# Third head group's score rows by DMA, and VectorE for the second batch's high halves and value copies, in an eight-core attention and FFN kernel

## The chip, the cores and the metric

The kernel runs on the 8 cores of one Trainium2 chip. Every core runs the same program on its own two sequences of 512 tokens. The metric is the device time of the slowest core in microseconds (us), as the median of three runs. A profile is one further execution, recorded on the slowest core.

## The reference

Sixteen sequences of 512 tokens with 128 features go through four layers, each a residual around a LayerNorm:

```
x = x + hash_attention(layernorm(x))     # 16 heads of 8, queries = keys, an additive mask
x = x + ffn(layernorm(x))
x = x + causal_attention(layernorm(x))   # one head of 128
x = x + ffn(layernorm(x))

hash_attention: qk = x @ qk_w.T + qk_b;  v = x @ v_w.T + v_b;  scores = qk . qk / sqrt(8)
    mask: 0 where the query's hash bit equals the key's, else -10000
    query's bit: (qk / |qk|) . hash_a[:8] >= 0
    key's bit: from qk scaled by 0.75 / the head's longest row, and from its squared norm
ffn:  xr, xk = mixes of x and x of the token before;  sigmoid(xr W_r) * (relu(xk W_k)^2 W_v)
```

## The kernel before

**Two plans.** A bound on the scores chooses at run time between a fast plan, which takes exponentials without a row maximum, and a general one. The inputs here take the fast plan, and all that follows is about it.

**Order of the work.** Each engine's work is written out by hand as a list of steps: `TENSOR_ORDER`, `VECTOR_ORDER`, `SCALAR_ORDER` and `POOL_ORDER`, lines 115 to 178. Engines meet only through semaphores, so an engine stands still when the next step of its own list waits, whatever stands behind that step. The order of TensorE's list also gives PSUM banks to steps in turn. In a step's name the first number is a batch, a piece, a unit or a quad (four heads, 256 queries, 256 keys), and F1 and F2 are the two FFNs.

**Preparation (`pre_...`).** A batch (sequence) is normalised and turned (`pre_norm`, `pre_xn`, `pre_turn`). `pre_proj` gives 256 times the query/key projection, and it is split into two fp16 numbers: `hi` (ScalarE, line 1033) and `lo`, the rest (VectorE, line 1173). The score matmuls contract 32 rows per head: `k16` holds for each head the rows hi, hi, lo, lo, and `q16` holds hi, lo, hi, lo. There are two ways to get them. **By selection:** TensorE multiplies `hi` and `lo` with 0/1 matrices (`pre_sel`, lines 738 and 739), ScalarE copies the result into `k16` (line 1048), and VectorE shuffles that into `q16` (line 1181). **By DMA:** SyncE's `fetch` (lines 1457 to 1471) writes `hi` and `lo` to DRAM three times and reads them back per group of four heads, two transfers a group. The table `SELECTS` (line 263) names what comes by selection: groups 0, 1 and 2 of batch 0. `FETCHED` (line 264) names the rest: group 3 of batch 0 and all four of batch 1. `pre_v` multiplies by the value weights and by the hash columns. VectorE reads the hash part out (line 1209), and ScalarE copies the values into `vd` (line 1054). `pre_sq`, `pre_n2`, `pre_long`, `pre_len` and `pre_bits` give the key's bits and, from `vd`, the value operand `v_aug` (lines 620 to 632).

**The attention stage.** There are 32 quads. `pair:n.0` and `pair:n.1` are two heads each: four score matmuls into one of two PSUM buffers (line 797), and one exponential of 128x1024 by ScalarE (line 1061). A pair may be written when the exponential two before it is done. `pv:n.0` and `pv:n.1` are the value products of half a quad, four matmuls each with 32 columns of `v_aug` as weights (line 815). After two groups of heads a sum of value products is complete: `evac` copies it to SBUF on VectorE (line 1235), `comb` turns it (line 828), and VectorE chooses by the query's bit, divides and adds it to `x_all`. Between quads TensorE's list has the steps of the next layers as soon as their units are ready: `f_turn`, `f_k`, `f_r`, `f_v` for an FFN, `c_turn`, `c_q`, `c_v`, `c_score`, `c_pturn`, `c_pv` for the causal attention. `fill` is a matmul on zeros that nobody reads.

**The tail.** Behind the last value product (`pv:31.1`) come the last group's `comb:7`, the rest of F1, the causal attention, F2 and the stores, for five units of 256, 256, 256, 128 and 128 tokens (units 0 and 1 are batch 0). Copies out of PSUM that either engine can do (`xt`, `relu`, `sq`, `add`, `cx`, `cq`, `cv`, `pt`) are given to an engine by the list in which they stand.

In the profile each matmul on fp32 operands is recorded twice, so half a quad's value products are x8 records, while a pair's score matmuls (fp16) are x4.

## Time and profile before

| | us |
|---|---|
| median of 3 runs | 116.51 (116.39 to 116.53) |
| profiled execution, its own time | 116.12 |
| its span, first to last instruction, slowest core | 114.3 |
| spans of the eight cores | 113.8 to 114.3 |
| mean granted TensorE clock, eight cores | 0.991 to 1.000 |

The span begins with the first instruction of the slowest core and ends with its last one, here SyncE's wait for the stores. The 1.8 us between span and time lie around it. Engines are named as in the profile: PE is TensorE's matmul part and PEld its weight loads, DVE is VectorE, ACT is ScalarE, POOL is GpSimd, SPq is SyncE's issuing of DMAs.

### The profile page before, as it was taken

What the parts mean: (1) busy time and instruction counts of PE and PEld (TensorE: products, weight loads), DVE (VectorE), ACT (ScalarE), POOL (GpSimd) and SP (SyncE); (2) the same over time, 40 slices, a digit from 0 to 9 for tenths busy, and PEclk for the clock granted to TensorE, in tenths of its full rate; (3) what the DMA queues carried; (4) which work ended last, traced back from release to release, by engine and by line L of the source; (5) the groups of instructions that cost most, each with busy time, mean ns of one, the idle gap of its engine ahead of it and who ended that gap; (6) DMA issues with size and microseconds to landing.
All of it is one profiled execution on the core that took longest, in us unless ns stands there. A gap on an engine that the chain in (4) does not pass through costs nothing.

```text
span 114.3 us, 3214 instructions; the slowest of 8 cores (113.8 to 114.3 us)
## 1 busy us (share of the span) xinstructions
PE 106.7 (93%) x1114; PEld 61.1 (53%) x1114; DVE 82.4 (72%) x329; ACT 88.7 (78%) x152; POOL 26.6 (23%) x47
## 2 busy tenths in 40 slices
PE   5989999999999999999999999999999999999930
PEld 2346565453243533543446464665586897688920
DVE  2666898603028449989656998989899889999940
ACT  4226999989999899899998999699644975585720
POOL 7556600000000003290013402000533056303100
PEclk9999999999999999999999999999999999999997
DMA  2895630146720000000000000000000000000140
GB/s 63 183 141 169 213 90 8 64 165 110 195 67 9 0 0 0 6 0 0 6 0 0 9 0 0 6 0 0 0 6 0 0 3 9 0 0 0 49 137 18
DMA packets 4852, 4.93 MB, mean 43 GB/s; under 512 B 480, under 2 KB 4576, under 8 KB 4832
## 3 DMA queue, kind: packets, MB, share of 16 engines
q1 hardware_dynamic: 4832, 4.68, 15.9%
q8 instruction: 10, 0.16, 0.7%
q14 instruction: 10, 0.08, 0.3%
HBM read 2.84 MB, written 1.84 MB: 41 GB/s over the span
## 4 chain that ended last, share of the span: by engine, by line
PE 82%; ACT 6%; DVE 3%; issue 3%; DMA 2%; POOL 1%; ACTq 0%; DVEq 0%
PE banks L815 26%; PE banks L797 15%; PE banks L902 4%; PE banks L917 4%; PE banks L828 4%; PE banks L710 4%; PE banks L866 4%; ACT e_buf L1061 4%; PE banks L844 3%; PE banks L859 3%; PE banks L721 2%; DMA x_all<-x 2%; PE banks L909 2%; PE banks L886 2%; PE banks L728 1%
## 5 line engine op out<-in xcount | busy, mean ns | idle before, releaser
L1061 ACT ACTIVATE e_buf<-banks 128x1024 f32<-128x1024 f32 x64 | 61.5, 1044 | 4.0 <-PE banks L797 3.7
L815 PE MATMUL banks<-e_buf,v_aug 128*32 128x256 f32 x512 | 35.1, 386 | 0.0
L606 POOL TENSOR_TENSOR rstd<-mean_var,minus_half 128x2 f32<-128x2 f32 (+2 forms) x18 | 12.7, 704 | 43.2 <-DVE mean_var L1093 43.1
L797 PE MATMUL banks<-rows 32*128 32x256 f16 x256 | 21.8, 273 | 0.3
L815 PEld LDWEIGHTS banks<-e_buf,v_aug 128*32 128x32 f32 x512 | 12.8, 109 | 12.3 <-issue 6.8
L797 PEld LDWEIGHTS banks<-rows 32*128 32x128 f16 x256 | 6.7, 92 | 19.1 <-ACT e_buf L1061 13.8
L613 DVE TENSOR_SCALAR xn<-x_all,mean_var,rstd 128x128 f32<-128x128 f32 x32 | 10.7, 372 | 1.2 <-POOL rstd L606 1.1
L1235 DVE COPY u_sb<-banks 128x512 f32<-128x512 f32 x8 | 5.5, 691 | 5.2 <-PE banks L815 5.1
L630 POOL TENSOR_TENSOR v_aug<-vd,v_aug 128x256 f32<-128x256 f32 x2 | 1.7, 882 | 30.4 <-DVE v_aug L1126 30.4
L1086 DVE BATCH_NORM_STATS2 stats<-x_all 128x6 f32<-128x128 f32 x32 | 7.8, 282 | 1.1 <-DMA x_all<-x 0.9
L710 PE MATMUL banks<-ident,xn 128*128 128x128 f32 x32 | 6.7, 294 | 0.3 <-DVE xn L613 0.2
L902 PE MATMUL banks<-xT_b,qb 128*128 128x128 f32 (+3 forms) x16 | 5.9, 454 | 0.2 <-ACT qb L1007 0.2
L1520 PE MATMUL banks<-warm 128*128 128x512 bf16 x11 | 4.8, 585 | 1.2 <-DVE warm L1539 1.2
L1072 ACT ACTIVATE prob<-prob,exp_bias 128x128 f32<-128x128 f32 (+3 forms) x8 | 4.5, 568 | 1.7 <-DVE exp_bias L1345 1.7
L917 PE MATMUL banks<-vb,probT 128*128 128x128 f32 x40 | 5.7, 276 | 0.0
L866 PE MATMUL banks<-w_vf,act_k 128*128 128x128 f32 x32 | 5.3, 283 | 0.0
L710 PEld LDWEIGHTS banks<-ident,xn 128*128 128x128 f32 x32 | 3.9, 144 | 2.6 <-issue 1.4
L917 PEld LDWEIGHTS banks<-vb,probT 128*128 128x128 f32 x40 | 5.1, 191 | 0.3 <-issue 0.3
L828 PE MATMUL banks<-ident,u_sb 128*128 128x128 f32 x32 | 5.1, 280 | 0.2 <-DVE u_sb L1235 0.2
L1316 DVE SCALAR_TENSOR_TENSOR gated<-gate,banks 128x256 f32<-128x256 f32 (+1 forms) x10 | 3.6, 359 | 2.2 <-PE banks L866 1.9
L721 PE MATMUL banks<-warm 128*128 128x512 bf16 x13 | 4.9, 379 | 0.0
L1013 ACT COPY probT<-banks 128x128 f32<-128x128 f32 (+3 forms) x8 | 3.3, 430 | 2.0 <-PE banks L909 2.0
(153 smaller groups left out, 177.6 us busy)
## 6 DMA issues: line engine op xcount, KB each, us to landing
rows<-halves_dram SPq DMA_DIRECT2D x10, 128.0 KB, 3.9
halves_dram<-hi SPq DMA_DIRECT2D x2, 256.0 KB, 2.4
...
```

The costliest lines, as they stand in the source:

```text
L606: nc.gpsimd.tensor_tensor(rstd[:, N.i, b, tiles], mean_var[:, N.i, b, tiles, 1], minus_half[:, 0:len(ts)], ALU.pow).then_inc(N.pow_ready, 1)
L613: last = nc.vector.tensor_scalar(xn[:, N.i % 3, b, t, :], x_all[:, b, t, :], mean_var[:, N.i, b, t, 0:1], rstd[:, N.i, b, t:t + 1], ALU.su ...
L710: last = nc.tensor.transpose(to[:, n * P:(n + 1) * P], xn[:, N.i % 3, b, t, :], ident[:])
L721: nc.tensor.matmul(free_bank(pe, plan, step), warm[:, 0:P], warm[:], start=True, stop=True)
L797: last = nc.tensor.matmul(s_buf[pair][:, h, r * u.width:(r + 1) * u.width], k16[own, u.b, q, (kt0 + r) * P:(kt0 + r + 1) * P], q16[own, u. ...
L815: last = nc.tensor.matmul(to[32 * h:32 * h + 32, at * u.width:(at + 1) * u.width], v_aug[:, u.b, kt, q * HQ + h, :], e_buf[:, n % E_BUFS, ...
L828: last = nc.tensor.transpose(to[:, at:at + P], u_sb[:, g % 2, of:of + P], ident[:])
L866: last = nc.tensor.matmul(to[:, n * P:(n + 1) * P], act_k[:, u.b, t * P:(t + 1) * P], w_vf[:], start=True, stop=True)
L902: nc.tensor.matmul(to[:, 0:(t + 1) * P], qb[:, u.b, t * P:(t + 1) * P], xT_b[:, u.b, 0:(t + 1) * P], start=True, stop=True).then_inc(CA.sc ...
L917: last = nc.tensor.matmul(to[:, 0:D], probT[:, t, n * P:(n + 1) * P], vb[:, u.b, n, 1:VB], start=(n == 0), stop=(n == t))
L1061: nc.scalar.activation(e_buf[:, n % E_BUFS, 2 * pair:2 * pair + 2, :], s_buf[pair], ACT.Exp, scale=SCALE_A / SPLIT ** 2).then_inc(HA.exp_d ...
L1086: ch.inc(nc.vector.bn_stats(stats[:, N.i, b, t, 0:6], x_all[:, b, t, :]))
```

## The change

It has three parts.

1. Group 2 of batch 0 moves from `SELECTS` to `FETCHED`. `pre_sel:3` is gone from all three lists, its selection matrices are no longer loaded, and `fetch` issues two more transfers for batch 0 (group 2 ahead of group 3).
2. For the third piece (batch 1) `hi` is computed by VectorE in `pre_proj:2`, and batch 1's values are copied to `vd` by VectorE in `pre_v:1`. ScalarE skips both.
3. All four lists are written anew.

The tables and functions:

```diff
@@ -260,8 +261,8 @@
 
 PIECES = [Piece(0, 0, 2), Piece(0, 2, 2), Piece(1, 0, 4)]
 
-SELECTS = [(0, 0, 0, 2), (0, 0, 2, 2), (0, 1, 0, 4), (0, 2, 0, 4)]
-FETCHED = [(0, 3)] + [(1, q) for q in range(NQ)]
+SELECTS = [(0, 0, 0, 2), (0, 0, 2, 2), (0, 1, 0, 4)]
+FETCHED = [(0, 2), (0, 3)] + [(1, q) for q in range(NQ)]
 
 
 def group_of(n):
@@ -1027,6 +1028,8 @@
                         nc.scalar.copy(xT_a[:, piece.b, piece.cols], bank_of(plan, step)[:, 0:piece.width]).then_inc(xT_at(p)[0], 1)
                 elif name == "pre_proj":
                     p, piece = step[1], PIECES[step[1]]
+                    if p == 2:
+                        continue
                     if p == 0:
                         act.wait_ge(w_256_ready, 1)
                     act.wait_ge(HA.qk_summed, p + 1)
@@ -1049,6 +1052,8 @@
                 elif name == "pre_v":
 
                     b = step[1]
+                    if b > 0:
+                        continue
                     for k in range(2):
                         act.wait_ge(HA.dots_ready, 2 * b + k + 1)
                         nc.scalar.copy(vd[:, b, 2 * k:2 * k + 2, :],
@@ -1169,6 +1174,11 @@
                         nc.vector.tensor_copy(xT_a[:, piece.b, piece.cols], bank_of(plan, step)[:, 0:piece.width]).then_inc(xT_at(p)[0], 1)
                 elif name == "pre_proj":
                     p, piece = step[1], PIECES[step[1]]
+                    if p == 2:
+                        dve.wait_ge(HA.hi_ready, p)
+                        dve.wait_ge(HA.qk_summed, p + 1)
+                        nc.vector.tensor_scalar(hi[:, piece.b, piece.cols], bank_of(plan, step)[:, 0:piece.width], b_256[:], None,
+                                                ALU.add).then_inc(HA.hi_ready, 1)
                     dve.wait_ge(HA.hi_ready, p + 1)
                     nc.vector.scalar_tensor_tensor(lo[:, piece.b, piece.cols], bank_of(plan, step)[:, 0:piece.width], b_256[:],
                                                    hi[:, piece.b, piece.cols], ALU.add, ALU.subtract).then_inc(HA.lo_ready, 1)
@@ -1210,6 +1220,10 @@
                                                 bank_of(plan, step, k)[:, 0:2 * VD].rearrange("p (t n) -> p t n", t=2)[:, :, D:VD],
                                                 attn_in[:, ATTN_VB + D:ATTN_VB + VD].unsqueeze(1).broadcast_to((P, 2, HEADS)),
                                                 ALU.add).then_inc(HA.dots_ready, 1)
+                        if b > 0:
+                            dve.wait_ge(HA.v_ready, 2 * b + k)
+                            nc.vector.tensor_copy(vd[:, b, 2 * k:2 * k + 2, :],
+                                                  bank_of(plan, step, k)[:, 0:2 * VD].rearrange("p (t n) -> p t n", t=2)[:, :, 0:D]).then_inc(HA.v_ready, 1)
                 elif name == "pre_dot":
                     b = step[1]
                     dve.wait_ge(HA.dots_ready, 2 * (b + 1))
@@ -1450,7 +1464,6 @@
             load_x(1)
             load_select(1)
             sp.dma_start(weights_in[:, BOUND_W:BOUND_W + ATTN_W], w_attn).then_inc(attn_loaded, 16)
-            load_select(2)
             load_x(2)
             sp.dma_start(rest_in[:], w_rest).then_inc(rest_loaded, 16)
 
```

The lists are not shown as text. What they do at three places is shown as the order of instructions. Behind the last value product each list changes as follows. VectorE's has `sq:F1.2`, `f_v:F1.2`, `add:F1.2`, `c_norm:2`, `c_aggr:2`, `pt:0.0`, `relu:F2.3` and `sq:F2.4` in addition, and no longer `cx:1`, `add:F1.3` and `add:F2.1`. TensorE's has `f_k:F1.2`, `f_r:F1.2` and `f_v:F1.2` in addition, and one `fill` less. Between `pair:5.0` and `pv:31.1`, TensorE's list has these uninterrupted pieces:

| | before | changed |
|---|---|---|
| pieces of one pair, of two pairs | 30, 12 | 30, 12 |
| pieces of value products, halves in them | 34, 57 | 31, 59 |
| pieces of other steps | 13 | 11 |
| value halves ahead of `pair:5.0` | 7 | 5 |

**VectorE, batch 1's preparation.** `L623` (changed kernel: `L624`) makes the first batch's `v_aug`. Before:

```order
L623 TENSOR_TENSOR v_aug<-vd,v_aug 128x32x2x8 x2
L1209 TENSOR_TENSOR dots<-banks,weights_in 128x32 x2
L1173 SCALAR_TENSOR_TENSOR lo<-banks,b,hi 128x512
L1191 TENSOR_REDUCE n_longest<-banks 128x16
L1192 COPY n<-banks 128x64
L1235 COPY u_sb<-banks 128x512
```

In the changed kernel:

```order
L624 TENSOR_TENSOR v_aug<-vd,v_aug 128x32x2x8 x2
L1219 TENSOR_TENSOR dots<-banks,weights_in 128x32
L1225 COPY vd<-banks 128x256
L1219 TENSOR_TENSOR dots<-banks,weights_in 128x32
L1225 COPY vd<-banks 128x256
L1180 TENSOR_SCALAR hi<-banks,b 128x512
L1183 SCALAR_TENSOR_TENSOR lo<-banks,b,hi 128x512
L1249 COPY u_sb<-banks 128x512
```

The two copies of `vd` and the `hi` of 512 columns now stand on VectorE between batch 0's value operand and `lo`.

**ScalarE, from the first piece's squares to the second batch.** `L1061` (changed: `L1066`) is the exponential of a pair. Before:

```order
L1039 ACTIVATE qk_sq<-banks,b 128x256
L1046 CAST rows<-banks 128x2x256
L1033 ACTIVATE hi<-banks,b 128x256
L1039 ACTIVATE qk_sq<-banks,b 128x256
L1054 COPY vd<-banks 128x256 x2
L1061 ACTIVATE e_buf<-banks 128x1024
L1048 CAST rows<-banks 128x256
L1048 CAST rows<-banks 128x512
L1061 ACTIVATE e_buf<-banks 128x1024
L1048 CAST rows<-banks 128x512
L1061 ACTIVATE e_buf<-banks 128x1024 x6
L1033 ACTIVATE hi<-banks,b 128x512
L1061 ACTIVATE e_buf<-banks 128x1024
```

In the changed kernel:

```order
L1042 ACTIVATE qk_sq<-banks,b 128x256
L1036 ACTIVATE hi<-banks,b 128x256
L1049 CAST rows<-banks 128x2x256
L1042 ACTIVATE qk_sq<-banks,b 128x256
L1051 CAST rows<-banks 128x256
L1059 COPY vd<-banks 128x256 x2
L1066 ACTIVATE e_buf<-banks 128x1024
L1051 CAST rows<-banks 128x512
L1066 ACTIVATE e_buf<-banks 128x1024 x9
L1042 ACTIVATE qk_sq<-banks,b 128x512
L1066 ACTIVATE e_buf<-banks 128x1024 x31
```

The cast of 512 columns for group 2, the `hi` of 512 columns and the second two `vd` copies are gone. The first exponential now stands behind the cast of the second piece.

**VectorE, from the last copy of a value sum to its addition.** `L1272` (changed: `L1286`) adds the last group of heads to `x_all`. Before:

```order
L1235 COPY u_sb<-banks 128x512
L997 COPY xT_b<-banks 128x256
L613 TENSOR_SCALAR xn<-x_all,mean_var,rstd 128x128 x2
L1249 SCALAR_TENSOR_TENSOR w_sel<-banks,hq 128x16 x2
L1253 TENSOR_TENSOR parts<-banks,w_sel 128x288
L1350 RECIPROCAL sums_rec<-sums 128x1
L1257 TENSOR_TENSOR total<-parts 128x144
L1261 RECIPROCAL ctx_rec<-total 128x16
L1357 SCALAR_TENSOR_TENSOR x_all<-banks,sums_rec,x_all 128x128
L1265 TENSOR_TENSOR ctx_sb<-total,ctx_rec 128x128
L1328 TENSOR_SCALAR key_bias<-vb,form_bias 128x2
L1272 TENSOR_TENSOR x_all<-x_all,ctx_sb 128x2x64
```

In the changed kernel:

```order
L1249 COPY u_sb<-banks 128x512
L1014 COPY probT<-banks 128x128
L983 TENSOR_TENSOR act_k<-act_k 128x256
L1263 SCALAR_TENSOR_TENSOR w_sel<-banks,hq 128x16 x2
L1267 TENSOR_TENSOR parts<-banks,w_sel 128x288
L1271 TENSOR_TENSOR total<-parts 128x144
L1330 SCALAR_TENSOR_TENSOR gated<-gate,banks 128x256
L1275 RECIPROCAL ctx_rec<-total 128x16
L991 TENSOR_TENSOR x_all<-x_all,gated 128x256
L1279 TENSOR_TENSOR ctx_sb<-total,ctx_rec 128x128
L1091 BN_STATS stats<-x_all 128x6 x2
L1286 TENSOR_TENSOR x_all<-x_all,ctx_sb 128x2x64
```

The square (`L983`), the gated product (`L1330`) and the addition (`L991`) of F1's unit 2, and the statistics of the causal norm's unit 2, now stand ahead of the last addition. Three steps of the causal attention (`L1350`, `L1357`, `L1328` before) went behind it.

**TensorE, the same place.** Before:

```order
L815 MATMUL banks<-e_buf,v_aug 32x256 x12
L797 MATMUL banks<-rows 128x256 x4
L815 MATMUL banks<-e_buf,v_aug 32x256 x20
L710 MATMUL banks<-ident,xn 128x128 x2
L909 MATMUL banks<-ident,prob 128x128 x3
L828 MATMUL banks<-ident,u_sb 128x128 x4
L721 MATMUL banks<-warm 128x512
L917 MATMUL banks<-vb,probT 128x128
L886 MATMUL banks<-xT_b,rest_in 128x256
L894 MATMUL banks<-rest_in,xT_b 128x129 x2
L917 MATMUL banks<-vb,probT 128x128 x2
```

In the changed kernel:

```order
L816 MATMUL banks<-e_buf,v_aug 32x256 x24
L845 MATMUL banks<-mix_k,rest_in 128x256
L910 MATMUL banks<-ident,prob 128x128
L711 MATMUL banks<-ident,xn 128x128 x2
L829 MATMUL banks<-ident,u_sb 128x128 x4
L860 MATMUL banks<-rest_in,mix_r 128x128 x2
L867 MATMUL banks<-w_vf,act_k 128x128 x2
L910 MATMUL banks<-ident,prob 128x128 x2
L918 MATMUL banks<-vb,probT 128x128
```

F1's three products of unit 2 (`L845`, `L860`, `L867`) now stand behind the last value products.

## Rows read from the trace of the kernel before

**Rows 1.** The page: busy time (share, instructions), and the chain that ended last.

```profile
PE 106.7 (93%) x1114; PEld 61.1 (53%) x1114; DVE 82.4 (72%) x329; ACT 88.7 (78%) x152; POOL 26.6 (23%) x47
...
PE 82%; ACT 6%; DVE 3%; issue 3%; DMA 2%; POOL 1%; ACTq 0%; DVEq 0%
```

**Rows 2.** Busy time by stretch: us, then PE, PEld, DVE, ACT, POOL, clock, DMA share.

```profile
24.20:82.44 58.24, 57.98 (x765) 27.33 (x762) 40.47 (x145) 53.71 (x64) 9.28 (x13) 1.00 0.09 20
82.44:110.35 27.91, 26.72 (x183) 22.20 (x182) 25.98 (x112) 17.63 (x59) 8.45 (x15) 1.00 0.06 17
```

**Rows 3.** The chain in order of time, attention stage: start us, us, what.

```profile
20.58 0.64 PE banks L815 x8
...
24.27 0.34 PE banks L797 x8
...
46.11 0.44 PE banks L828 x4
46.55 0.32 PE banks L797 x4
46.87 1.00 PE banks L815 x16
...
50.69 0.59 PE banks L828 x4
...
51.81 0.57 PE banks L815 x8
...
82.44 0.70 DVE u_sb L1235
```

**Rows 4.** The chain again, FFN products for one unit, and value products of two.

```profile
74.43 0.43 PE banks L844 x2
...
76.63 0.45 PE banks L859 x4
77.08 0.89 PE banks L866 x8
```

**Rows 5.** ScalarE's largest group between 24.20 and 82.44: busy us, mean ns, idle before.

```profile
L1061 ACT ACTIVATE e_buf<-banks 128x1024 f32<-128x1024 f32 x54 | 51.4, 1038 | 3.8 <-PE banks L797 3.6
```

**Rows 6.** ScalarE's timeline, start of the exponentials: start us, us, instruction.

```profile
11.83 1.05 ACT L1061 ACTIVATE e_buf<-banks 128x1024 f32<-128x1024 f32 x1
...
14.39 0.64 ACT L1048 CAST rows<-banks 128x512 f16<-128x512 f32 x1
14.86 3.86 ACT L1061 ACTIVATE e_buf<-banks 128x1024 f32<-128x1024 f32 x4
...
20.69 0.69 ACT L1033 ACTIVATE hi<-banks,b 128x512 f16<-128x512 f32 x1
21.26 1.04 ACT L1061 ACTIVATE e_buf<-banks 128x1024 f32<-128x1024 f32 x1
22.16 0.67 ACT L1054 COPY vd<-banks 128x256 f32<-128x256 f32 x2
22.68 1.08 ACT L1061 ACTIVATE e_buf<-banks 128x1024 f32<-128x1024 f32 x1
```

**Rows 7.** VectorE's timeline, the same stretch.

```profile
11.10 0.86 DVE L1086 BATCH_NORM_STATS2 stats<-x_all 128x6 f32<-128x128 f32 x4
12.00 0.40 DVE L1093 BATCH_NORM_AGGREGATE mean_var<-stats 128x2 f32<-128x9 f32 x4
...
15.41 0.68 DVE L1181 STREAM_SHUFFLE rows<-rows 128x512 f16<-128x512 f16 x1
16.01 0.27 DVE L1196 TENSOR_REDUCE head_longest<-banks 16x1 f32<-16x128 f32 x1
```

**Rows 8.** VectorE's timeline, the square of one FFN unit of 256 tokens.

```profile
76.46 0.42 DVE L982 TENSOR_TENSOR act_k<-act_k 128x256 f32<-128x256 f32 x1
```

**Rows 9.** SyncE's timeline, batch 0's fetch; and the time to landing of all ten.

```profile
14.00 1.24 SPq L1471 DMA_DIRECT2D rows<-halves_dram  x2
...
DMA to landing us min/median/max: 2.5/3.9/4.5
```

More of the change, by code:

```diff
@@ L121 @@
-pv:8.0 pair:11.0 pv:8.1 pv:9.0 pair:11.1 pv:9.1 pair:12.0 store:2 comb:1 pv:10.0 pair:12.1 pair:13.0 pre_len:1 pv:10.1
-pv:11.0 pair:13.1 pv:11.1 pair:14.0 pv:12.0 pair:14.1 pv:12.1 pv:13.0 pair:15.0 pair:15.1 pv:13.1 pv:14.0 pair:16.0
-fill:3 comb:2 evac:2 pair:16.1 pv:14.1 pv:15.0 evac:3 pair:17.0 pair:17.1 pv:15.1 pv:16.0 pair:18.0 pv:16.1 pair:18.1
-comb:3 f_turn:F1.0 pair:19.0 pv:17.0 pair:19.1 pv:17.1 pair:20.0 pv:18.0 evac:4 pair:20.1 pv:18.1 pair:21.0 f_r:F1.0
-f_k:F1.0 pair:21.1 pv:19.0 pv:19.1 pair:22.0 pair:22.1 pv:20.0 pv:20.1 pv:21.0 pair:23.0 f_v:F1.0 comb:4 pair:23.1
@@ L126 @@
-pair:24.0 pv:21.1 pv:22.0 evac:5 pv:22.1 pair:24.1 pv:23.0 pair:25.0 pv:23.1 f_turn:F1.1 c_turn:0 pair:25.1 pair:26.0
-comb:5 c_q:0 c_v:0 pv:24.0 pair:26.1 pair:27.0 pv:24.1 pv:25.0 pv:25.1 pv:26.0 pair:27.1 pair:28.0 f_k:F1.1 f_turn:F1.2
-pv:26.1 pv:27.0 pv:27.1 pair:28.1 evac:6 pair:29.0 c_score:0.0 f_r:F1.1 f_k:F1.2 c_score:0.1 pair:29.1 pair:30.0 comb:6
-f_r:F1.2 f_v:F1.1 f_v:F1.2 pair:30.1 pair:31.0 pv:28.0 pv:28.1 pv:29.0 pair:31.1 pv:29.1 pv:30.0 pv:30.1 pv:31.0
-pv:31.1 c_turn:1 c_pturn:0.0 c_pturn:0.1 comb:7 fill:4 c_pv:0.0 c_q:1 c_v:1 c_pv:0.1 c_turn:2 c_score:1.2 fill:5
@@ L131 @@
-c_score:1.3 c_q:2 c_v:2 f_turn:F1.3 c_pturn:1.2 c_score:2.0 f_turn:F1.4 c_score:2.1 evac:7 f_k:F1.3 f_k:F1.4 f_r:F1.3
-f_r:F1.4 f_v:F1.3 c_pturn:1.3 c_pturn:2.0 f_v:F1.4 c_pv:1.2 c_pturn:2.1 c_pv:1.3 f_turn:F2.0 c_turn:3 c_pv:2.0 c_pv:2.1
-c_q:3 fill:6 c_v:3 c_turn:4 c_score:3.2 c_q:4 store:3 fill:7 c_v:4 c_score:4.3 c_pturn:3.2 fill:8 f_k:F2.0 f_turn:F2.1
-c_pv:3.2 f_r:F2.0 fill:9 f_turn:F2.2 c_pturn:4.3 fill:10 f_k:F2.1 fill:11 c_pv:4.3 store:4 f_r:F2.1 f_turn:F2.3
-f_v:F2.0 f_k:F2.2 f_r:F2.2 f_v:F2.1 f_r:F2.3 f_turn:F2.4 f_k:F2.3 f_v:F2.2 f_k:F2.4 f_v:F2.3 f_r:F2.4 fill:12 f_v:F2.4
+pre_norm:0 pre_xn:0 pre_norm:1 pre_turn:0 pre_xn:1 pre_proj:0 pre_turn:1 fill:0 pre_proj:1 pre_sel:0 pre_v:0 pair:0.0
@@ new lines @@
+pair:13.1 pv:12.0 pv:12.1 pair:14.0 pre_len:1 comb:2 pair:14.1 pv:13.0 pair:15.0 pv:13.1 pair:15.1 pv:14.0 pair:16.0
+pv:14.1 pair:16.1 pv:15.0 pv:15.1 pair:17.0 pair:17.1 evac:2 pv:16.0 pv:16.1 pair:18.0 comb:3 evac:3 f_turn:F1.0
+pair:18.1 pv:17.0 pair:19.0 pv:17.1 evac:4 pv:18.0 pair:19.1 pair:20.0 f_k:F1.0 f_r:F1.0 pair:20.1 pv:18.1 pair:21.0
+pv:19.0 pv:19.1 pair:21.1 pv:20.0 pair:22.0 pv:20.1 pair:22.1 pv:21.0 pair:23.0 f_v:F1.0 f_turn:F1.1 store:1 comb:4
+pair:23.1 evac:5 pair:24.0 pv:21.1 store:2 pv:22.0 pv:22.1 pair:24.1 pv:23.0 pv:23.1 pair:25.0 pair:25.1 f_k:F1.1
@@ new lines @@
+comb:5 f_r:F1.1 c_turn:0 pair:26.0 pair:26.1 pv:24.0 pv:24.1 pair:27.0 c_q:0 f_v:F1.1 pair:27.1 c_v:0 c_score:0.0
+pair:28.0 pv:25.0 store:3 pv:25.1 pair:28.1 pair:29.0 pv:26.0 pv:26.1 pair:29.1 pv:27.0 pv:27.1 pair:30.0 evac:6
+f_turn:F1.2 c_score:0.1 comb:6 pair:30.1 pair:31.0 pv:28.0 pv:28.1 pair:31.1 evac:7 pv:29.0 pv:29.1 pv:30.0 pv:30.1
+pv:31.0 pv:31.1 f_k:F1.2 c_pturn:0.0 c_turn:1 comb:7 f_r:F1.2 f_v:F1.2 c_pturn:0.1 c_pv:0.0 c_q:1 fill:5 c_v:1
+c_score:1.2 c_pv:0.1 fill:6 fill:7 c_turn:2 f_turn:F1.3 c_score:1.3 c_q:2 c_v:2 f_k:F1.3 f_r:F1.3 c_score:2.0
@@ L136 @@
+f_turn:F1.4 store:4 c_pturn:1.2 f_v:F1.3 c_score:2.1 f_k:F1.4 f_r:F1.4 c_pturn:1.3 f_v:F1.4 c_pv:1.2 c_pturn:2.0
+f_turn:F2.0 fill:8 c_pturn:2.1 c_turn:3 c_pv:1.3 c_q:3 c_v:3 c_pv:2.0 c_pv:2.1 c_turn:4 c_score:3.2 c_q:4 f_k:F2.0
+c_v:4 c_score:4.3 c_pturn:3.2 f_turn:F2.1 f_r:F2.0 fill:9 c_pv:3.2 f_turn:F2.2 c_pturn:4.3 fill:10 fill:11 f_k:F2.1
+c_pv:4.3 f_r:F2.1 f_v:F2.0 f_turn:F2.3 f_r:F2.2 f_k:F2.2 f_v:F2.1 f_k:F2.3 f_r:F2.3 f_turn:F2.4 f_v:F2.2 f_k:F2.4
+f_v:F2.3 f_r:F2.4 f_v:F2.4 fill:12
 """
@@ new lines @@
+comb_rec:1 fold comb_ctx:1 comb_add:1 f_norm:F1.0 evac:2 pre_len:1 f_aggr:F1.0 comb:2 comb_total:2 pre_bits:1 f_xn:F1.0
+comb_rec:2 evac:3 comb_ctx:2 comb_add:2 xt:F1.0 f_step:F1.0 f_mix:F1.0 comb:3 relu:F1.0 comb_total:3 comb_rec:3
+comb_ctx:3 sq:F1.0 comb_add:3 f_norm:F1.1 evac:4 f_aggr:F1.1 f_xn:F1.1 f_v:F1.0 add:F1.0 comb:4 comb_total:4 c_norm:0
+comb_rec:4 f_step:F1.1 c_aggr:0 f_mix:F1.1 evac:5 c_xn:0 relu:F1.1 comb_ctx:4 comb_add:4 cx:0 sq:F1.1 comb:5
+comb_total:5 cq:0 f_v:F1.1 comb_rec:5 comb_ctx:5 comb_add:5 add:F1.1 cv:0 c_norm:1 c_bias:0 f_norm:F1.2 c_aggr:1
```

69 lines of the change are left out of this document (32 added, 37 removed).

## The prediction

> **What bounds the kernel now.** I read the page first, then the chain in order of time, then the busy times by stretch, then ScalarE's and VectorE's timelines around the places that the change touches.
>
> The page shows TensorE's matmul part busy for 93% of the span and ScalarE for 78%, and 82% of the chain that ended last lies on TensorE [rows 1]. By stretch [rows 2] there are two stages. In the attention stage, 24.20 to 82.44 us, TensorE has records in 57.98 of 58.24 us and ScalarE in 53.71. In the tail, 82.44 to 110.35 us, TensorE has 26.72 of 27.91 and VectorE 25.98: two engines are nearly full there. A busy matmul record can contain waiting, so I price TensorE's work piece by piece from the chain [rows 3, 4]:
>
> - a piece of one pair 0.32 us, of two pairs 0.34;
> - value products: one half 0.57, two halves 1.00, so 0.14 per piece and 0.43 per half;
> - a `comb` 0.44 in front of a pair and 0.59 elsewhere, so 0.15 per piece of other steps; `f_k` 0.43, `f_r` 0.45, `f_v` 0.45.
>
> Against the counts in the section on the change, the stage before comes to: pairs 30 x 0.32 + 12 x 0.34 = 13.7; value products 34 x 0.14 + 57 x 0.43 = 29.3; other steps about 11.0, priced in the same way, plus 13 x 0.15 = 13.0. That is 56.0 us. The chain needs 58.2 for it, from 24.27 to 82.44 [rows 3], so **TensorE works for 56.0 us and is held up for 2.2 us.** In the same stretch ScalarE is idle for 3.8 us, waiting for scores [rows 5]. The two hold each other up in turn, and TensorE has the larger sum.
>
> **The change, part by part, against the profiled execution (116.12 us; the median of the runs is 116.51).**
>
> *The start.* ScalarE loses the cast for group 2 (14.39 to 14.86, 0.47), the high half of 512 columns (20.69 to 21.26, 0.57) and two value copies (22.16 to 22.68, 0.52), start to start [rows 6]: 1.56 us. But VectorE's statistics and aggregation of the third piece, 11.10 to 12.40 [rows 7], now stand ahead of the hash sums for which ScalarE's first value copies wait, and the cast of the second piece went ahead of the first exponential. That exponential starts about 0.9 us later than at 11.83 (I bound this by 0.4 and 1.3: the cast alone, and the whole 1.30 of VectorE). Of 1.56, about 0.5 is left when the exponential of `pair:5.0` starts, because ScalarE then waits for `lo`. VectorE makes both halves behind the value operand: `hi`, for which the trace has no row on VectorE, costs about 0.70, by its PSUM copy of 512 columns into `u_sb` [rows 3] (bounds 0.57 and 0.75, ScalarE's figure and a margin), and two copies of 256 columns cost about 0.8. So batch 1's `lo` comes some 1.2 us later than before. Its rows are needed only at `pair:16.0`, over 15 us on; this costs nothing.
>
> *The value operand.* VectorE loses the shuffle of group 2 ahead of the head maximum (15.41 to 16.01, 0.60 [rows 7]). The casts and maxima ahead of it wait for a later ScalarE, so between 0 and 0.6 is left. I take 0.25, nearer to the low end, because that wait of 0.9 sits on the same chain. The first value product then starts at 20.3, not 20.58 [rows 3]. TensorE reaches `pair:5.0` after five halves and two pairs, 0.57 + 0.43 + 0.32 + 0.57 + 0.32 + 0.57 + 0.43 = 3.2 us on, at 23.5. The chain before reached it at 24.27. That is 0.77 earlier, with two halves (0.86) still to do, so this alone is worth nothing.
>
> *The DMA rows.* The first two transfers were issued at 14.00, and one lands after 3.9 us (at most 4.5) [rows 9]. Group 2's land by about 19, group 3's by about 20.5. `pair:4.0` reads group 2 at about 21.3. Nothing waits, with 2 us to spare. The two selection matmuls that disappear lay beside ScalarE's work and a `fill`. I count them as nothing.
>
> *TensorE's stage.* The same pairs; value products 31 x 0.14 + 59 x 0.43 = 29.7; others 11.0 - 1.33 (F1's `f_k`, `f_r`, `f_v` of unit 2, 0.43 + 0.45 + 0.45) + 0.3 for a `fill`, and 11 x 0.15, = 11.6. Sum 55.0. Started at 23.5 it ends at 78.5 without a hold-up. The 2.2 us of hold-ups have two bounds: 0, if ScalarE, lighter by 1.1 us more here (`cv:0` and `cq:0` to VectorE, about 0.5 by the value copies' price; the gate of F1's unit 2 and its waits into the tail, one copy `xt:F1.1` back), is never waited for; and 3.5, if VectorE's longer list adds to them. I take 2.3, since the strict alternation of one pair and one half remains. **The stage ends at 80.8, 1.6 us earlier.**
>
> *The tail.* It takes over those 1.33 us on TensorE and drops a `fill` (0.2). On VectorE it takes over a square (0.42 [rows 8]), a gated product and an addition of the same size, the statistics of two tiles (half of 0.86 and of 0.40 [rows 7], 0.63), a copy and two half-size steps (0.75 by the same rows), and gives up 1.1 us (one copy and two additions, to ScalarE and GpSimd): net 1.5 us, with a margin for hand-overs 1.7. VectorE's idle time in the tail is 27.91 - 25.98 = 1.9 us [rows 2], and it lies mostly near the end, so not all of it can take this work in. At the front of the tail I can follow it: the last addition to `x_all` waits for the square, the gated product, F1's addition and the statistics (1.7 us), and no longer for three steps of the causal attention (0.8). So the tail grows by 0.9 us; bounds 0 (all of it falls into idle time) and 1.7 (none does).
>
> Sum: -1.6 + 0.9 = -0.7. By the profiled execution 116.12 becomes 115.4; by the median of the runs **116.51 becomes 115.8**. A difference of 0.2%, 0.23 us, is about what a measurement of this kernel can tell from no change.
>
> **The rivals.**
>
> *A. ScalarE sets the pace of the stage, chance 0.12.* For it: TensorE's weight loads fill only 53% of the span, against ScalarE's 78% [rows 1], and the hold-ups of 2.2 us are waits for exponentials. Then the stage gets back all that ScalarE loses and has not lost again at the start, 0.5 + 1.1 us, and 0.8 of the hold-ups beside: 80.0, -2.4, and the tail fills idle time by half, +0.4. Sum -2.0: 114.5. Against it: ScalarE is idle for 3.8 us in the stage while it waits for TensorE [rows 5]. The Trainium skill (Perfetto Trace Analysis, Identifying the Most-Contended Engine) has a rule on this side: matmul busy time is a poor measure of how near TensorE is to its limit and weight-load time a better one, while occupancy is fair for ScalarE; by it ScalarE would be the engine to relieve. The trace's chain, 82% on TensorE, speaks against that rule here.
>
> *B. VectorE's queue decides, slower, chance 0.24.* Its list in the second half of the stage carries `cq:0`, `cv:0` and F1's addition of unit 0, each ahead of a copy for which TensorE waits (`evac:5`, `cx:0`, `cq:0`, `evac:6`). If each of these is late by 0.3 us or more, the stage gains 0.8 instead of 1.6, and the tail, where VectorE has no room early, takes the whole 1.7. Sum +0.9: 117.4. The point from which it decides: the tail, from the last value product to the last addition, is longer than 29.5 us (27.9 before). For it: 25.98 of 27.91 us busy. Against it: VectorE is busy for only 40.47 of 58.24 us in the stage [rows 2].
>
> *C. Nothing measurable, chance 0.15.* The stage's gain is real, but the work moved behind it (1.33 us on TensorE, 1.6 on VectorE) costs its full price: -1.6 + 1.6 = 0, 116.5.
>
> *D. The third group's rows come too late, chance 0.02.* They would have to land later than 21.3, that is 7.3 us after the issue. Each us more holds up `pair:4.0` and all behind it: up to +1, 117.5.
>
> The forecast itself has 0.47.
>
> **How the numbers follow.** The predicted time is the forecast's, 115.8. Its own bounds are 114.9 (hold-ups of 1.5, tail +0.8) and 116.6 (hold-ups of 3, tail +1.0). The range reaches to A on one side and to B on the other: 114.5 to 117.4. Faster by over 0.2%: A and most of the forecast, 0.12 + 0.43 = 0.55. Within 0.2%: C and a little of the forecast, 0.17. Slower: B, D and what is left, 0.28.
>
> **What would show it.** In the profile of the changed kernel: the first exponential near 12.7 and the one of `pair:5.0` near 24.2; the first value product near 20.3; no wait of the score matmuls for a DMA; the last value product ending near 80.8; ScalarE's idle time in the stage above 3.8 us; the last addition about 28.8 us after the last value product. The prediction is wrong if the stage ends after 82 or the tail is over 29.5 us long (B), if the stage ends before 79.5 (A), or if a pair of the third group waits for its rows (D).

## The result, and the profile after

The changed kernel takes **117.12 us** (median of 20 runs; the kernel before 116.47 in 20 runs beside them). The ratio is **1.0051, interval 1.0033 to 1.0069: slower by 0.5%**. Forecast were 115.8 and the range 114.5 to 117.4; the time lies in the range, on its slow side. The profiled execution took 117.33 us. Here and below, medians are over all runs, and ratios leave out the slow ones, in which a die ran at a lower clock or the time lay over 1.5% above the fastest run.

The first thing to look at is the list of cores:

```profile
core 0: 115.5 us, clock 0.998
core 1: 114.2 us, clock 1.000
core 2: 113.9 us, clock 0.994
core 3: 115.5 us, clock 1.000
...
core 5: 115.4 us, clock 0.987
```

Cores 0, 3 and 5 are late, and the metric is the slowest core. The three cores not shown have 114.4 and 114.5. Before, the eight cores lay between 113.8 and 114.3. So two questions must be kept apart: what the change does to a typical core, and why single cores fall behind it. Over all compared runs (18 after, 108 before) the median core went from 114.01 to 114.33 us, and the slowest core stands 0.88 us above the median one (standard error 0.10) where it stood 0.56 (0.03). Each is worth about 0.3 of the 0.6 us.

**A typical core.** Core 1, busy time by stretch: from the scores of `pair:5.0` to the last copy `u_sb`, and from there to the end of the last addition. Columns as in [rows 2].

```profile
23.03:81.05 58.02, 57.68 (x768) 27.55 (x769) 38.41 (x139) 53.17 (x61) 8.56 (x12) 1.00 0.12 30
81.05:110.80 29.75, 28.75 (x192) 23.14 (x192) 27.72 (x119) 18.63 (x61) 9.46 (x16) 1.00 0.04 15
```

The same core of the kernel before, its tail:

```profile
82.50:110.56 28.06, 26.88 (x183) 22.27 (x182) 26.02 (x112) 17.63 (x59) 8.43 (x15) 1.00 0.05 17
```

The stage ends 1.45 us earlier, the tail is 1.69 us longer. In the tail VectorE is busy for 1.70 us more, and **its idle time is what it was: 28.06 - 26.02 = 2.04 before, 29.75 - 27.72 = 2.03 after.** None of the work that was moved there went into a gap. TensorE's idle time is about the same too: 28.06 - 26.88 = 1.18 before, 29.75 - 28.75 = 1.00 after.

ScalarE's timeline at the start, core 1, against [rows 6]:

```profile
12.59 1.04 ACT L1066 ACTIVATE e_buf<-banks 128x1024 f32<-128x1024 f32 x1
...
13.97 4.90 ACT L1066 ACTIVATE e_buf<-banks 128x1024 f32<-128x1024 f32 x5
19.32 3.79 ACT L1066 ACTIVATE e_buf<-banks 128x1024 f32<-128x1024 f32 x4 [0.46 <-PE banks L798]
23.00 0.69 ACT L1042 ACTIVATE qk_sq<-banks,b 128x512 f32<-128x512 f32 x1
23.57 2.87 ACT L1066 ACTIVATE e_buf<-banks 128x1024 f32<-128x1024 f32 x3
```

The first exponential is at 12.59. Ten exponentials are made by 23.1, and 23.57 is the one of `pair:5.0`. The chain of waits on the same core, against [rows 3]:

```profile
19.74 1.07 PE banks L816 x16
20.81 0.32 PE banks L798 x4
...
40.44 0.20 ACT e_buf L1066
...
41.36 0.61 ACT e_buf L1066
...
46.78 1.11 ACT e_buf L1066
...
47.93 0.39 PE banks L798 x4
...
59.67 0.64 PE banks L867 x4
...
82.63 0.27 DVE w_sel L1263 x2
...
85.11 0.19 DVE x_all L1286
...
86.45 0.49 DVE xn L614 x2
...
87.07 0.56 PE banks L711 x3
```

The chain of the kernel before, core 1:

```profile
39.40 0.07 ACT e_buf L1061
...
43.03 1.06 ACT e_buf L1061
...
60.17 0.64 PE banks L866 x4
...
82.50 0.70 DVE u_sb L1235
...
83.34 0.63 PE banks L828 x4
```

Four things are to be seen. The first value product starts at 19.74. From 40.4 to 47.9 eight exponentials follow each other and TensorE waits for them; before, the chain has such a run of five, from 39.4 to 44.1. All the same, TensorE starts `f_v:F1.0`, with the same pairs, value halves and FFN steps behind it, at 59.67 instead of 60.17. And the tail begins with 4.5 us on VectorE, 82.6 to 87.1, where the chain before went over to TensorE at 83.3. The last addition to `x_all` in VectorE's timeline, before and after:

```profile
85.92 0.28 DVE L1272 TENSOR_TENSOR x_all<-x_all,ctx_sb 128x128 f32<-128x128 f32 x1
```

```profile
85.03 0.27 DVE L1286 TENSOR_TENSOR x_all<-x_all,ctx_sb 128x128 f32<-128x128 f32 x1
```

It starts 85.92 - 82.50 = 3.42 us behind the copy `u_sb` before, and 85.03 - 81.05 = 3.98 us behind it after.

**The late cores.** Core 0 waited for the second piece of `x`. Its VectorE timeline (first row), and core 1's:

```profile
6.92 0.49 DVE L1091 BATCH_NORM_STATS2 stats<-x_all 128x6 f32<-128x128 f32 x2 [1.28 <-DMA x_all<-x]
```

```profile
5.55 0.49 DVE L1091 BATCH_NORM_STATS2 stats<-x_all 128x6 f32<-128x128 f32 x2 [0.21 <-DMA x_all<-x]
```

Core 3 had its data at 5.25. Its TensorE was slow, as the timeline shows (core 3, then core 1, the same instructions):

```profile
6.42 1.06 PE L1533 MATMUL banks<-warm 128*128 128x512 bf16 x2
7.28 1.06 PE L729 MATMUL banks<-xT_a,w 128*128 128x256 f32 x2
```

```profile
5.80 0.59 PE L1533 MATMUL banks<-warm 128*128 128x512 bf16 x2
6.42 0.70 PE L729 MATMUL banks<-xT_a,w 128*128 128x256 f32 x2
```

Two filler products of 512 columns end after 1.06 us instead of 0.59, and the next pair starts 0.86 us on instead of 0.62. The profile gives 1.00 as the granted clock of the stretch on both cores. The durations alone point to the lower level, 1.2 GHz, on core 3, and to 2.4 on core 1; that is an inference. From 9.4 us on the two run alike, core 3 later by 1.1 to 1.25 us, and it stays so to the end: value product 20.97, last copy `u_sb` 82.30, last addition 111.60.

Core 5 is late in a third way. Its last addition starts at 110.26, earlier than core 1's at 110.51, but its last stores take longer. SyncE's timeline, core 5 and then core 1:

```profile
107.69 5.22 SPq L1494 DMA_DIRECT2D out<-x_all  x5
```

```profile
107.94 3.31 SPq L1494 DMA_DIRECT2D out<-x_all  x5
```

From the start of the last addition to the end of the span it has 5.1 us, the other seven cores 3.5 to 4.2, and the eight cores before 3.5 to 4.2.

### The profile page after: what moved, and what is told of

Its sections match the earlier page's. It is cut to its first block, busy times and chain, and to the rows that moved or that the text cites. A ratio compares the mean times of both kernels' runs of the same rounds, so it can differ in the third digit from the quotient of the medians.

```text
span 115.5 us, 3197 instructions; the slowest of 8 cores (113.9 to 115.5 us)
## 1 busy us (share of the span) xinstructions
PE 106.7 (92%) x1112; PEld 61.2 (53%) x1112; DVE 83.1 (72%) x331; ACT 87.4 (76%) x146; POOL 26.9 (23%) x48
## 4 chain that ended last, share of the span: by engine, by line
PE 67%; ACT 6%; DVE 5%; issue 3%; DVEq 0%; ACTq 0%
PE banks L816 23%; PE banks L798 13%; ACT e_buf L1066 6%; PE banks L867 4%; PE banks L903 4%; PE banks L918 3%; PE banks L845 3%; PE banks L829 3%; PE banks L711 3%; PE banks L860 2%; PE banks L910 2%; PE banks L895 1%; PE banks L887 1%; PE banks L722 1%; PE banks L753 1%
## 5 line engine op out<-in xcount | busy, mean ns | idle before, releaser
L1066 ACT ACTIVATE e_buf<-banks 128x1024 f32<-128x1024 f32 x64 | 61.3, 1036 | 4.0 <-PE banks L798 3.4
L798 PE MATMUL banks<-rows 32*128 32x256 f16 x256 | 22.4, 273 | 0.3 <-ACT e_buf L1066 0.2
L867 PE MATMUL banks<-w_vf,act_k 128*128 128x128 f32 x32 | 5.6, 289 | 0.1
L1533 PE MATMUL banks<-warm 128*128 128x512 bf16 x11 | 4.4, 539 | 1.2 <-DVE warm L1552 1.2
L1263 DVE SCALAR_TENSOR_TENSOR w_sel<-banks,hq 128x16 f32<-128x16 f32 x16 | 2.0, 169 | 4.7 <-PE banks L829 4.6
L1330 DVE SCALAR_TENSOR_TENSOR gated<-gate,banks 128x256 f32<-128x256 f32 (+1 forms) x10 | 3.7, 365 | 2.1 <-PE banks L867 2.0
L867 PEld LDWEIGHTS banks<-w_vf,act_k 128*128 128x128 f32 x32 | 4.4, 190 | 1.0 <-issue 0.7
L1072 ACT ACTIVATE gate<-banks 128x256 f32<-128x256 f32 (+1 forms) x10 | 3.3, 331 | 2.0 <-PE banks L860 1.6
```

What stands on the lines that cost most here:

```text
L798: last = nc.tensor.matmul(s_buf[pair][:, h, r * u.width:(r + 1) * u.width], k16[own, u.b, q, (kt0 + r) * P:(kt0 + r + 1) * P], q16[own, u. ...
L867: last = nc.tensor.matmul(to[:, n * P:(n + 1) * P], act_k[:, u.b, t * P:(t + 1) * P], w_vf[:], start=True, stop=True)
L1066: nc.scalar.activation(e_buf[:, n % E_BUFS, 2 * pair:2 * pair + 2, :], s_buf[pair], ACT.Exp, scale=SCALE_A / SPLIT ** 2).then_inc(HA.exp_d ...
```

## The experiments

All are timed in the same way, against the kernel before on the same chip. "Old orders" are those of the kernel before. For each I give the first value product, the start of the last `u_sb` (stage end) and the tail, start of that copy to start of the last addition, on a core that is not late. By this measure the kernel before has 20.6, 82.45 and 27.7, the changed one 19.7, 81.05 and 29.4. A core is called late when its span is over 0.8 us above the median core of its run: 0.18 a run before (19 in 108 runs), 0.67 after (12 in 18).

**e1_spare_load.** The load restored where it was removed.

```diff
             sp.dma_start(weights_in[:, BOUND_W:BOUND_W + ATTN_W], w_attn).then_inc(attn_loaded, 16)
+            sp.dma_start(select_in[:, SEL_QS + 1:SEL_QS + 2], select[:, SEL_QS + 1:SEL_QS + 2]).then_inc(spare_loaded, 16)
             load_x(2)
```

> The changed kernel with one 64 KB load put back where the third selection matrix was loaded (between w_attn and the third piece of x); nothing reads it. Theory T2 (the start decides: without this load the later loads follow closer and one core of the eight is late with its second piece of x or its weights): the spread of the cores shrinks, the slowest core is at most 0.5 us above the median core, and the time falls to about 116.4. Theory T1 (the typical core decides: the work moved behind the stage costs its full price, the spread is chance): nothing changes, 117.1 +/- 0.2, slowest core again about 1 us above the median core.

117.05 us, ratio 1.0051 (1.0026 to 1.0077). Late cores 2 in 11 runs, slowest above median 0.68, but the median core at 114.62. There are fewer late cores than in the changed kernel (0.18 a run, not 0.67), as T2 expected, but the time did not move, while the median core is 0.3 us slower, for a reason that no trace here shows.

**e2_dve_halves_only.** The kernel before with the hunks of `pre_proj` and `pre_v`, nothing else.

> The kernel before with only the second batch's high halves and value copies moved to VectorE, old orders. ScalarE loses 1.1 us of work ahead of its exponentials of pairs 4 and 5, where TensorE had two value halves in hand. T1: at most 0.3 us faster or no change, 116.2 to 116.6; the stage ends at most 0.5 us earlier than 82.4, the tail is 27.7 as before. Rival (VectorE's queue decides, the added 1.5 us on VectorE delays the value operand or the evacuations): slower, 116.8 to 117.5, first value product after 20.8.

116.60 us, 1.0014 (0.9992 to 1.0036). Stage end 82.65, 0.2 us later than before, tail 27.75. This part alone brings nothing.

**e3_third_fetched_only.** The kernel before with the other part.

```diff
-SEL_QS = 3
+SEL_QS = 2
-SELECTS = [(0, 0, 0, 2), (0, 0, 2, 2), (0, 1, 0, 4), (0, 2, 0, 4)]
+SELECTS = [(0, 0, 0, 2), (0, 0, 2, 2), (0, 1, 0, 4)]
-FETCHED = [(0, 3)] + [(1, q) for q in range(NQ)]
+FETCHED = [(0, 2), (0, 3)] + [(1, q) for q in range(NQ)]
-            load_select(2)
```

> The kernel before with only the third head group's rows fetched by DMA, old orders less its selection step. ScalarE loses a cast of 0.47 us ahead of the exponential of pair 1.0, VectorE a shuffle of 0.60 ahead of the value operand. T1: the first value product comes 0.3 to 0.9 us earlier, the stage ends 0.3 to 0.8 earlier, the tail stays 27.7: 115.8 to 116.3, if the typical core decides. T2 (load order): this kernel lacks the load too, so its slowest core is 1 us above its median core, and the time is 116.5 to 117.0 although the median core is faster.

116.60 us, 1.0003 (0.9975 to 1.0032). First value product 20.5, stage end 82.35, tail 27.6: a tenth earlier, less than the low end of what was expected.

**e4_both_old_orders.** Both parts, `pre_sel:3` taken out of the old orders.

> Both parts of the change together, with the orders of the kernel before. T1 (the new orders, not the two parts, cost the tail its 1.7 us): the stage ends 0.5 to 1.2 us earlier than before with the tail at 27.7 to 28: 115.3 to 116.0. Rival (the parts themselves bring nothing, the stage's gain came from moving F1's unit 2 out of it): 116.3 to 116.6, stage end 82.2 or later. T2 adds about 0.6 to either by one late core.

117.45 us, 1.0024 (0.9987 to 1.0061). The median is high because in five of its twelve runs the slowest core had a granted clock of 0.964 to 0.985 over the span; the ratio is without these. Stage end 82.4, tail 27.6. So the parts alone bring nothing, and the rival was right: what the stage gained came with the new orders.

**e5_new_start.** Both parts; new orders up to `pair:5.1` on TensorE and ScalarE and up to `evac:0` on VectorE, then the old ones.

```diff
 pre_proj:2 pair:2.1 pre_v:1 pair:3.0 pair:3.1 pv:0.0 evac:0 pv:0.1 pair:4.0 pv:1.0 pair:4.1 pv:1.1 pv:2.0 pair:5.0
-pair:5.1 pv:2.1 pv:3.0 pv:3.1 pair:6.0 pre_n2:1 pair:6.1 pair:7.0 pv:4.0 pv:4.1 pair:7.1 comb:0 pre_long:1 pair:8.0
+pair:5.1 store:1 pv:2.1 pv:3.0 pre_n2:1 pair:6.0 pv:3.1 pv:4.0 pair:6.1 pv:4.1 pair:7.0 pv:5.0 pair:7.1
```

> Both parts of the change and its new orders up to the exponential of pair 5.1 (TensorE, VectorE up to the copy evac:0), then the orders of the kernel before. Theory T1 (the new start brings 0.7 to 0.9 us at the first value product, the moved work in the tail costs more than it): first value product near 19.8, the tail is 27.7 as before; if the start's gain lives to the end of the stage, it ends near 81.7 and the time is 115.7 to 115.9. Rival (the gain of the start is lost in the stage, since ScalarE's exponentials set the pace there): stage ends at 82.3 to 82.5, 116.4. A wider spread of the cores from the new start would add 0.3.

**116.04 us, 0.9970 (0.9950 to 0.9990): faster than both kernels.** First value product 19.6, stage end 82.1, tail 27.6. Of 0.95 us at the first value product 0.35 is left at the end of the stage. Three later kernels with the same start (e13, e14 and e16, below) have ratios of 0.9981 to 0.9992, with intervals that pass 1, so the gain in the metric is put at 0.1% to 0.3%.

**e6_new_to_21.** As e5, but the new orders reach to `pair:21.0` (VectorE to `comb_add:3`).

> Both parts and the new orders up to pair 21.0, then the old orders, so F1's unit 2 stays in the attention stage. T1: stage ends 0.3 to 0.7 later than in e5 or the same, tail 27.7; 115.7 to 116.3. If it is slower than e5 by 0.5, the new orders of the stage's first half cost something of their own.

116.90 us, 1.0033 (1.0006 to 1.0059). Stage end 82.5, tail 27.65: 0.4 to 0.6 us later than e5 at the end of the stage. This does not price the new order of the first half, since the loss sits where the two orders are joined. In the changed kernel two value halves stand between `pair:21.0` and `pair:21.1`, in the kernel before two FFN products. At the joint nothing stands between them, and TensorE waits for an exponential. Core 1, TensorE's timeline, and its chain at `f_v:F1.0`:

```profile
55.36 0.39 PE L799 MATMUL banks<-rows 32*128 32x256 f16 x4
56.48 0.39 PE L799 MATMUL banks<-rows 32*128 32x256 f16 x4 [0.73 <-ACT e_buf L1067]
```

```profile
60.46 0.64 PE banks L868 x4
```

On core 1 of e5 `f_v:F1.0` starts at 59.90, and on core 1 of the changed kernel, which has the same new order and no such wait, at 59.67; the first exponentials of the three lie within 0.1 us of each other. So the new order of the first half costs nothing up to this point, and what e6 lost, it lost at its joint.

**e7_new_tail_alone.** Neither part; old orders up to `pair:23.0` (VectorE to `comb_add:3`), new ones behind.

> The kernel before with neither part, old orders up to pair 23.0 (VectorE up to comb_add:3), the new orders behind that: F1's f_k, f_r, f_v of unit 2 and their VectorE steps go behind the last value product. T1 (moved work costs its full price in the tail, its absence from the stage gives back only a part): the stage ends 0.5 to 1.0 us earlier (near 81.7), the tail is 29.3 to 29.5; 117.0 to 117.4. Rival (the move is neutral, 1.33 us either side): 116.4.

117.81 us, 1.0137 (1.0099 to 1.0175). Core 3, the stage's end and the last addition:

```profile
81.58 0.69 DVE L1237 COPY u_sb<-banks 128x512 f32<-128x512 f32 x1 [1.05 <-PE banks L817]
...
111.17 0.29 DVE L992 TENSOR_TENSOR x_all<-x_all,gated 128x128 f32<-128x128 f32 x1
```

The stage gives back 0.8 us, the tail is 29.6. **Moving F1's unit 2 behind the stage costs 1.9 us and returns 0.8.** The work moved and its new order came together here; no run has the one without the other.

**e8_tail_relief.** The changed kernel, VectorE's front of the tail relieved:

```diff
-comb:7 comb_total:7 f_v:F1.2 comb_rec:7 add:F1.2 comb_ctx:7 c_norm:2 comb_add:7 c_aggr:2 f_norm:F1.3 f_norm:F1.4 ...
+comb:7 comb_total:7 comb_rec:7 comb_ctx:7 comb_add:7 f_norm:F1.3 f_aggr:F1.3 f_norm:F1.4 c_rec:0.1 f_v:F1.2 ...
```

TensorE's `c_turn:2` went behind `f_turn:F1.3` with it.

> The changed kernel with VectorE's gated product, addition and statistics of F1's unit 2 moved behind the last comb and the statistics of F1's units 3 and 4 (TensorE's c_turn:2 and the steps of ScalarE and GpSimd that hang on it one place back). T1a (VectorE is what makes the tail's front late): the tail falls from 29.4 to 28.6 to 29.0 and the time by 0.4 to 0.8, to 116.3 to 116.7. T1b (TensorE's 1.33 us more set the tail, VectorE waits beside it): at most 0.2, 116.9 to 117.1.

120.95 us, 1.0411 (1.0374 to 1.0448): both expectations missed. The last comb's addition came 0.7 us earlier (3.3 us behind the copy `u_sb`, not 4.0), but TensorE, in its fixed order, now stood before the turn of `c_turn:2`, whose operand VectorE made last: that turn starts at 89.73 instead of 87.07. The edit is no test of T1a or T1b. It shows that the tail's front is a loop through both engines: a VectorE step that goes back makes TensorE late. And it had a second price, told under the hardware below.

**e9_start_to_3.** As e5, the new orders ending after `pair:3.1`; so `pv:0.0` again stands behind `pair:4.0`.

> As e5 (both parts, new start, old rest, 116.04 there), but the new orders end after pair 3.1 and VectorE's second low half instead of pair 5.1 and evac:0. If e5's gain is all made before the first value product, first value product at 19.6 to 19.8 and the same time within 0.2. If it needs the new order of value halves around pairs 4 and 5, the stage ends at 82.4 again, 116.4.

116.48 us, 1.0001 (0.9980 to 1.0021). First value product 20.7, stage end 82.6. The whole gain of e5 lies in the order of the value halves around pairs 4 and 5, for which the operand is ready earlier.

**e10_start_scalar_halves.** e5 without the second part.

```diff
-                    if p == 2:
-                        continue
```

and the like for `pre_v` and on VectorE; `pre_proj:2` and `pre_v:1` ahead of `pair:4.0` and `pair:4.1` in ScalarE's order.

> e5 with the second part of the change undone: ScalarE makes the second batch's high half ahead of the exponential of pair 4.0 and its two value copies ahead of pair 4.1. It takes back 1.1 us of ScalarE work between the first value product and pair 5. If the part matters once the start is early: 0.2 to 0.6 us slower than e5, 116.3 to 116.7, exponential of pair 5.0 near 24.5. If e2 (part alone brought nothing) holds here too: as e5, 116.0 to 116.2.

125.2 us, 118.72 the lowest of 6, and no ratio: TensorE's clock fell on some core in nearly every run, which is told below. On the cores of the profiled execution whose clock did not fall and that were not late from the start, the stage ends at 83.1 to 83.8, 1.0 us or more later than in e5, where 0.2 to 0.6 was expected. The second part, worth nothing with the old orders (e2), is needed by the new start.

**e11_three_fills** and **e12_one_memset.** The price of work in the middle of the tail, engine by engine.

```diff
-                    nc.tensor.matmul(free_bank(pe, plan, step), warm[:, 0:P], warm[:], start=True, stop=True)
+                    to = free_bank(pe, plan, step)
+                    for _ in range(4 if step[1] == 8 else 1):
+                        nc.tensor.matmul(to, warm[:, 0:P], warm[:], start=True, stop=True)
```

```diff
                 elif name == "c_bias":
                     u = plan.rest[step[1]]
+                    if u.i == 3:
+                        nc.vector.memset(scratch[:], 0.0)
```

> The changed kernel with three more filler products (0.21 us each on TensorE, they compute nothing that is read) at the one near 94 us, in the middle of the tail; VectorE untouched. If TensorE sets the tail (T1b), the tail grows by their whole 0.64, from 29.4 to 30.0, and the time to 117.6 to 117.8. If VectorE does, at most 0.2.

> The changed kernel with one memset of 512 columns more on VectorE (0.5 to 0.6 us, nobody reads it) ahead of c_bias:3 near 96 us, in the middle of the tail; TensorE untouched. If VectorE sets the tail (T1a), the tail grows by 0.5 and the time to 117.5 to 117.7; if TensorE does and VectorE's slack of 2 us takes it in, at most 0.2. Both this and the run with three fillers growing by their full size would mean that the two are tied by hand-overs, and work moved there costs its price on either.

e11: 117.97 us, 1.0115 (1.0083 to 1.0147). e12: 118.25 us, 1.0118 (1.0085 to 1.0151). Both times hold more than the tail, since both had more late cores (4 and 8). By the tail alone, core 4 of each, last copy `u_sb` and last addition:

```profile
80.91 0.69 DVE L1251 COPY u_sb<-banks 128x512 f32<-128x512 f32 x1 [1.05 <-PE banks L818]
...
110.71 0.29 DVE L993 TENSOR_TENSOR x_all<-x_all,gated 128x128 f32<-128x128 f32 x1
```

```profile
80.87 0.69 DVE L1250 COPY u_sb<-banks 128x512 f32<-128x512 f32 x1 [1.05 <-PE banks L817]
...
110.78 0.29 DVE L992 TENSOR_TENSOR x_all<-x_all,gated 128x128 f32<-128x128 f32 x1
```

In the changed kernel core 4 goes from 81.02 to 110.48, 29.46. With the fillers it takes 29.80: +0.34 for 0.64 us of TensorE. With the memset it takes 29.91: +0.45 for a row of 0.485 us on VectorE, which started at 97.4, 16.5 us into the tail. Both engines are paid there, VectorE almost at full price, TensorE at half; each was tried at one place only. The Trainium skill (Perfetto Trace Analysis, Identifying the Most-Contended Engine) takes occupancy as a fair measure of VectorE's nearness to its limit; with 27.72 of 29.75 us busy, this trace agrees.

**e13 to e16**, the loads at the start: e5 with the load of e1 (e13), e5 with `sp.wait_ge(x_loaded[1], 16)` ahead of `load_x(2)` (e14) or behind it (e16), and the kernel before with

```diff
-            load_select(2)
             load_x(2)
+            load_select(2)
```

as e15.

> e5 (both parts, new start, old rest) with the 64 KB load put back between w_attn and the third piece of x; nothing reads it. Counting cores whose span is over 0.8 us above the median core of their run: 0.2 a run in kernels that have this load, 0.7 in kernels that lack it. T2 (the load spaces the later ones): 0.2 late cores a run and 115.8 to 116.0. Rival (chance): 0.4 or more a run, as e5, 116.0.

> e5 with the load of the third piece of x, and the weights behind it, issued only when the second piece has landed (near 5.4 us, not 3.52). If late cores come from the second piece colliding with these loads, none has its second statistics after 6.0 us, at most 0.2 late cores a run, and 115.7 to 115.9, unless the third piece then lands after 10.7 us, where VectorE takes its statistics; then the first exponential is late by as much, 116.2 or more. Cores that are late because TensorE's products run at 1.2 GHz near 7 us stay.

> The kernel before, its third selection matrix loaded behind the third piece of x instead of ahead of it, so that w_attn and the third piece follow each other as in the changed kernel. T2: the count of late cores rises from 0.2 a run to 0.5 or more, time 116.6 to 116.8. Rival (the order of the loads is not it): 0.2 a run, 116.4.

> e5 with only w_rest (449 KB) held until the second piece of x has landed. If w_rest is what delays the second piece on some cores: as e14 without its risk, at most 0.2 late cores a run, 115.7 to 115.9. If it isn't: as e5, 116.0, 0.4 a run.

| run | us | ratio | median core | late cores |
|---|---|---|---|---|
| e13 | 116.27 | 0.9981 (0.9958 to 1.0005) | 113.76 | 4 in 12 runs |
| e14 | 116.18 | 0.9992 (0.9972 to 1.0013) | 113.65 | 5 in 11 |
| e15 | 116.36 | 1.0006 (0.9982 to 1.0030) | 113.95 | 3 in 11 |
| e16 | 116.21 | 0.9992 (0.9967 to 1.0016) | 113.63 | 7 in 12 |

None helps, and e15 does not bring the late cores into the kernel before. In e14's profile no core has its second statistics after 5.7 us, as expected of it, yet late cores remain in its other runs. **T2 stays open.** Three pairs of kernels differ by this load or its place, and each time the one with the load in its old place has fewer late cores: 0.18 a run against 0.67 (e1, changed kernel), 0.33 against 0.42 (e13, e5), 0.18 against 0.27 (before, e15). The last two differences are small beside their counts, and no time followed from any of them. All three versions of e5 have a median core 0.25 to 0.4 us below 114.01, which confirms e5's gain in the typical core (113.69), while the slowest core takes part of it away.

## Why the prediction was wrong, step by step

The forecast was -0.7 us; a typical core shows +0.2 to +0.3, the metric +0.6. Of the 1.3 us between them the tail makes 0.8, the stage 0.15 and the spread of the cores 0.3.

- *The start.* First exponential at 12.59 (forecast 12.7): right. That of `pair:5.0` at 23.57 (24.2), first value product at 19.74 (20.3), TensorE at `pair:5.0` at 23.03 (23.5): right in kind, each 0.5 to 0.6 earlier than forecast. The maximum and the keys behind it gained the whole shuffle, and the wait that I set against it did not come.
- *VectorE's halves.* `hi` took 0.74 (forecast 0.70), the two copies 0.42 each (0.8 together): right, and free, though only beside the new start (e10).
- *The DMA rows.* No score product waits for one: the first fetch is issued at 13.71, and the twelve land after 4.0 us at most, against `pair:4.0` at 20.8. Rival D did not come.
- *TensorE's stage.* Its end, 81.05, is 1.45 us earlier (forecast 1.6, at 80.8), but two errors nearly cancel in this. It began 0.5 us earlier than forecast, and by the same piece prices the hold-ups are 58.02 - 55.0 = 3.0 us, not 2.3. At `f_v:F1.0` the changed kernel is 0.5 us ahead of the kernel before (59.67 and 60.17). Behind that it gains only 0.95 more, although 1.33 us of work was taken out there; e7 shows much the same (0.8). So what I took out of this stage at its full price gave back 0.6 to 0.7 of it.
- *The tail*, **the step that failed.** I followed the front, 1.7 us of added VectorE steps less 0.8 of removed ones, and let the rest fall into idle time: +0.9, bounds 0 and 1.7. It grew by 1.69, the upper bound. At the front it grew by 3.98 - 3.42 = 0.56, less than the 0.9 that I counted, so the missing 1.1 us lie behind it. The causal steps that I counted as removed were only pushed behind the front, and from there on no idle time took them in (2.04 and 2.03 us, above). e7 has a growth of 1.9 us without the rest of the change, and e11 and e12 show that added work there costs 0.5 (TensorE) and 0.9 (VectorE) of its size. I had given the tail bounds of 0 and 1.7, but in the forecast's own bounds, 114.9 and 116.6, I let it vary only from 0.8 to 1.0.
- *The rivals.* For a typical core rival C is what happened: the stage's gain is real, and the moved work costs its full price, -1.45 + 1.69. I gave it 0.15. The sign that I named for B, a tail over 29.5 us by its end, came (29.6 to 29.75) without B's mechanism: the stage gained 1.45 us, not the 0.8 that late copies would have left. A sign that two rivals share cannot tell them apart. A is refuted by the stage's end. In the metric the result is B's sign, and half of it has a cause that no rival named: the spread of the cores, 0.3 us. That the time lies in the range is luck: the range reached up to 117.4 for B's sake, and B did not happen.
- *The rule of the Trainium skill* that I weighed for A (Perfetto Trace Analysis, Identifying the Most-Contended Engine) pointed at ScalarE as the engine to relieve. Lightened by 1.1 us alone (e2) it gave nothing, which speaks against it here. But the same 1.1 us given back to ScalarE under the new start cost 1.0 us of the stage (e10), and runs of exponentials do hold TensorE up, so ScalarE was nearer to being the bound than the chain's 82% on TensorE [rows 1] let me think.

**What stays open.** Why the changed kernel has more late cores. Three forms are seen: a late second piece of `x`, a TensorE that is slow until 9 us, and late last stores. The slow TensorE is found with the load of the third selection matrix in its old place (e1, e2) and without it. A second piece whose statistics start at 6.0 us or later is found on none of the 40 profiled cores of kernels with the load there (before, e1, e2, e7, e13), and on six cores of the others (changed kernel, e3, e12, e15, e16). These are too few to decide. Open too is how much of the tail's growth is the moved work itself and how much its order.
